# Three quarters of the x tiles loaded in transposed form, then loaded again in natural form

**Profiler page.** The page is one execution under the profiler, slowest core; times in us unless marked ns, Lnnn a source line. Parts: engine busy times, 40 slices in busy tenths (PEclk is TensorE's granted clock), DMA queues, the critical chain, the costliest instruction groups (busy, mean ns, idle before and its releaser), DMA issues.

```text
span 3123.8 us, 51838 instructions; the slowest of 8 cores (3098.3 to 3123.8 us)
## 1 busy us (share of the span) xinstructions
PE 3041.6 (97%) x20144; PEld 1905.1 (61%) x20144; DVE 1804.9 (58%) x2718; ACT 800.6 (26%) x1179; POOL 167.0 (5%) x306
## 2 busy tenths in 40 slices
PE   6999999999999999999999999999989989999998
PEld 6878874444444444444444444444468878878887
DVE  2352226667665676657665676656655564745655
ACT  2221102233333333333333332333310111110201
POOL 2000000000000000000000000000010011010100
PEclk9999999999999999999999999999999999999999
DMA  9611398884555435554455535554486876878865
GB/s 148 104 47 29 64 177 248 249 210 88 98 116 118 95 85 118 115 115 90 100 116 114 100 83 116 115 115 91 115 273 192 258 242 209 289 217 249 283 216 176
DMA packets 154095, 467.00 MB, mean 149 GB/s; under 512 B 11392, under 2 KB 94464, under 8 KB 118784
## 3 DMA queue, kind: packets, MB, share of 16 engines
q0 software_dynamic: 36832, 186.83, 33.0%
q1 hardware_dynamic: 114000, 264.26, 25.7%
q10 hardware_dynamic: 3024, 12.58, 1.2%
HBM read 482.67 MB, written 109.05 MB: 189 GB/s over the span
## 4 chain that ended last, share of the span: by engine, by line
PE 91%; DMA 5%; DVE 2%; issue 1%; ACT 0%; POOL 0%; DVEq 0%; SPq 0%; ACTq 0%; POOLq 0%
PE bA L508 28%; PE dp L656 23%; PE bC L508 14%; PE bB L508 7%; PE av L445 7%; PE zp L488 6%; PE tw L522 2%; DMA ar<-hid 1%; DMA wr<-w2p 1%; PE sc L399 1%; PE av L364 1%; DMA xs<-xk 1%; PE tp L386 1%; PE pja L364 1%; DMA atd<-atr 1%
## 5 line engine op out<-in xcount | busy, mean ns | idle before, releaser
L508 PE MATMUL bA<-yr,wraw 128*128 128x512 f16 x2048 | 483.8, 379 | 0.0
L656 PE MATMUL dp<-wr,ar 128*128 128x256 bf16 x3072 | 423.3, 275 | 33.6 <-DVE as L918 27.4
L1187 ACT ACTIVATE snap<-bA 128x512 f32<-128x512 f32 x384 | 229.6, 598 | 811.1 <-PE bA L508 806.4
L508 PEld LDWEIGHTS bA<-yr,wraw 128*128 128x128 bf16 x2048 | 200.3, 98 | 241.4 <-issue 0.2
L656 PEld LDWEIGHTS dp<-wr,ar 128*128 128x128 bf16 x3072 | 302.1, 99 | 72.9 <-issue 36.1
L656 PE MATMUL dp<-wt,as 128*128 128x256 bf16 x2048 | 309.8, 275 | 0.0
L900 DVE TENSOR_TENSOR wt<-wr 128x1024 bf16<-128x1024 bf16 x128 | 88.2, 689 | 286.4 <-DMA wr<-w2p 176.0
L445 PE MATMUL av<-pt,xs 128*128 128x256 bf16 x2048 | 241.4, 273 | 6.2 <-ACT pt L1120 3.5
L508 PE MATMUL bB<-yr,wraw 128*128 128x512 f16 x1024 | 241.9, 379 | 0.0
L1265 ACT ACTIVATE pp<-dp 128x512 f32<-128x512 f32 x95 | 56.8, 598 | 682.9 <-PE dp L656 680.0
L962 DVE TENSOR_TENSOR snap<-snap,bC 128x512 f32<-128x512 f32 x128 | 87.6, 685 | 231.5 <-PE bC L508 231.4
(11 more groups left out here) (167 smaller groups left out, 4104.2 us busy)
## 6 DMA issues: line engine op xcount, KB each, us to landing
wr<-w2p SPq DMA_DIRECT2D x124, 1024.0 KB, 7.0
wraw<-w1tp POOLq DMA_DIRECT2D x32, 1024.0 KB, 8.8
wraw<-w3tp POOLq DMA_DIRECT2D x32, 1024.0 KB, 12.7
trx<-w2ch POOLq DMA_DIRECT2D x32, 1024.0 KB, 11.1
hid<-hst SPq DMA_DIRECT2D x64, 512.0 KB, 11.6
w2p<-tr SPq DMA_DIRECT2D x32, 1024.0 KB, 19.7
ar<-hid SPq DMA_DIRECT2D x48, 512.0 KB, 9.0
zb<-bo POOLq DMA_DIRECT2D x16, 1024.0 KB, 11.4
```

The source lines that it names most:

```text
L508: mm = t.matmul(bank[:], wk(k), yk(k), start=(first and k == 0), stop=(last and k == 7), skip_group_check=True)
L656: mm = t.matmul(bank[bk][:, col:col + 256], lhs, rhs, start=(kg == 0 and c == 0 and col == 0), stop=(kg == 7 and c == 3), skip_group_check ...
L1187: s.activation(snap[q % 2][:, idx, :], bank[:], AF.Copy).then_inc(s_snap, 1)
```

**Starting point.**

| | us |
|---|---|
| three timed runs | 3119.0, 3503.48, 3386.36 |
| their median | 3386.36 |
| the profiled execution's own time | 3125.3 |
| its span on the slowest core (core 7) | 3123.8 |
| spans of the eight cores | 3098.3 to 3123.8 |
| TensorE busy in that span | 3041.6 (97%) |
| VectorE busy | 1804.9 (58%) |
| ScalarE busy | 800.6 (26%) |

**Reference program.**

```python
state = einsum('blh,hr->blr', x, Ws)
action = einsum('blh,hr->blr', x, Wa)
q = einsum('bir,bjr->bij', state, action) / 16      # causal
out = einsum('bij,bjh->bih', softmax(q), x)         # the values are x
attn = einsum('bih,ho->bio', out, Wo.T) + bo
x = layernorm(x + attn)
hidden = fwht(silu(x @ W1.T) * (x @ W3.T))
x = layernorm(x + hidden @ W2.T)
```

**Change tried.** There is a second input, `xt`: for the tiles of pairs 4 to 15 it holds the same numbers with the model dimension on the partitions, 16 blocks of 256 columns a pair. These twelve pairs are loaded from it in two halves each, into the places of their natural tiles in `xs`, and projected straight from there, with neither transposes nor copies. Once a pair has been projected, its natural tiles are loaded over it from `xk`. Pairs 0 to 3 go as before. The first pair is loaded as two whole tiles ahead of `wsa`, the mask behind the natural tiles of pairs 1 to 3. The product with the weights waits for the natural tiles.

```diff
@@ -71,8 +71,12 @@
 
 
 
+X_PAIRS = 4
+N_XG = 4 * X_PAIRS
+
+
 TG = {}
-_n = 64
+_n = N_XG
 for _p in PAIRS:
     for _g in range(t_groups(2 * _p)):
         for _i in range(2):
@@ -110,6 +114,7 @@
     nc = bass.Bass("TRN2", target_bir_lowering=False)
 
     d_xk = nc.dram_tensor("xk", [L, D], F32, kind="ExternalInput").ap()
+    d_xt = nc.dram_tensor("xt", [16 - X_PAIRS, 128, 4096], F32, kind="ExternalInput").ap()
     d_wsa = nc.dram_tensor("wsa", [128, 16, 512], F32, kind="ExternalInput").ap()
     d_wot = nc.dram_tensor("wot", [D, D], F32, kind="ExternalInput").ap()
     d_bo = nc.dram_tensor("bo", [1, D], F32, kind="ExternalInput").ap()
@@ -256,7 +261,7 @@
         s_cst2 = sem("s_cst2")
         s_mask = sem("s_mask")
         s_wsa = [sem(f"s_wsa{i}") for i in range(4)]
-        s_x0 = [sem(f"s_x0{i}") for i in range(4)]
+        s_xt = [[sem(f"s_xt{h}_{i}") for i in range(2)] for h in range(16 - X_PAIRS)]
         s_x = [sem(f"s_x{i}") for i in range(16)]
         s_tp = sem("s_tp")
         s_tpd = sem("s_tpd")
@@ -353,29 +358,37 @@
             def proj(G):
                 h, g = G // 4, G % 4
                 a_, s_ = pjx[h % 2]
-                t.wait_ge(s_tpd if G % 2 == 0 else s_tpa, G // 2 + 1)
+                if h < X_PAIRS:
+                    t.wait_ge(s_tpd if G % 2 == 0 else s_tpa, G // 2 + 1)
+                elif g % 2 == 0:
+                    t.wait_ge(s_xt[h - X_PAIRS][g // 2], 16)
                 if g == 0 and h >= 2:
                     t.wait_ge(s_pjev, 2 * (h - 1))
                 if h == 0:
                     t.wait_ge(s_wsa[g], 16)
+
+                def xt(k, w):
+                    if h < X_PAIRS:
+                        return xT[:, g, k * 256:k * 256 + w]
+                    c = ((4 * g + k) % 8) * 256
+                    return xs[:, 2 * h + g // 2, c:c + w]
+
                 for k in range(4):
                     kk = 4 * g + k
                     for m in range(2):
                         t.matmul(a_[:, m * 256:(m + 1) * 256], wsl(kk)[:, m * 128:(m + 1) * 128],
-                                 xT[:, G % 4, k * 256:(k + 1) * 256],
+                                 xt(k, 256),
                                  start=(kk == 0 and m == 0), stop=(kk == 15), skip_group_check=True)
                     for m in range(2):
                         mm = t.matmul(s_[:, m * 128:(m + 1) * 128],
                                       wsl(kk)[:, 256 + m * 128:256 + (m + 1) * 128],
-                                      xT[:, G % 4, k * 256:k * 256 + 128],
+                                      xt(k, 128),
                                       start=(kk == 0 and m == 0), stop=(kk == 15), skip_group_check=True)
                 mm.then_inc(s_prj, 1)
 
             def x_transposes(G):
                 h, g = G // 4, G % 4
-                if h == 0:
-                    t.wait_ge(s_x0[g], 16)
-                elif g == 0:
+                if g == 0:
                     t.wait_ge(s_x[h], 32)
                 if G >= 2:
                     t.wait_ge(s_tpd if G % 2 == 0 else s_tpa, G // 2)
@@ -414,9 +427,9 @@
                         G = TG[j, gg]
                         if gg == 0:
                             t.wait_ge(s_exp, SEQ_OF[j] + 1)
-                        if G in (64, 65):
-                            t.wait_ge(s_tpd if i == 0 else s_tpa, 32)
-                        elif G >= 68:
+                        if G in (N_XG, N_XG + 1):
+                            t.wait_ge(s_tpd if i == 0 else s_tpa, N_XG // 2)
+                        elif G >= N_XG + 4:
                             t.wait_ge(s_tpd if i == 0 else s_tpa, G // 2 - 1)
                         for b in range(min(8, 2 * (j + 1) - 8 * gg)):
                             kb = 8 * gg + b
@@ -431,6 +444,8 @@
 
                 def weights_ready(kb):
 
+                    if kb % 2 == 0:
+                        t.wait_ge(s_x[kb // 2], 32)
                     if kb % 8 == 0:
                         t.wait_ge(s_tpd, TG[2 * p, kb // 8] // 2 + 1)
                         t.wait_ge(s_tpa, TG[2 * p + 1, kb // 8] // 2 + 1)
@@ -458,7 +473,7 @@
 
             t.wait_ge(s_cst, 16)
             for G in range(65):
-                if G < 64:
+                if G < N_XG:
                     x_transposes(G)
                 if G >= 1:
                     proj(G - 1)
@@ -727,7 +742,8 @@
                         score(j, b)
 
             for G in range(0, 64, 2):
-                x_copy(G)
+                if G < N_XG:
+                    x_copy(G)
                 if G % 4 == 0 and G >= 4:
                     proj_out(G // 4 - 1)
                 if G in (12, 16):
@@ -1318,17 +1335,25 @@
         def _(g):
             g.dma_start(out=ident_bf[:], in_=d_ident).then_inc(s_cst, 16)
 
+            def x_rows(h):
+                for kt in (2 * h, 2 * h + 1):
+                    g.dma_start(out=xs[:, kt, :], in_=d_xk[kt * 128:(kt + 1) * 128, :]).then_inc(s_x[h], 16)
+
+            x_rows(0)
             for c in range(4):
-                g.dma_start(out=xs[:, 0:2, c * 512:(c + 1) * 512],
-                            in_=d_xk[0:256, c * 512:(c + 1) * 512].rearrange("(t p) d -> p t d", p=128)
-                            ).then_inc(s_x0[c], 16)
                 g.dma_start(out=(wsa0[:], wsa1[:], wsa2[:, 0:4, :], wsa2[:, 4:8, :])[c],
                             in_=d_wsa[:, 4 * c:4 * c + 4, :]).then_inc(s_wsa[c], 16)
+            for h in range(1, X_PAIRS):
+                x_rows(h)
             g.dma_start(out=mask_bf[:], in_=d_mask).then_inc(s_mask, 16)
-            for h in range(1, 16):
-                for tt in range(2):
-                    kt = 2 * h + tt
-                    g.dma_start(out=xs[:, kt, :], in_=d_xk[kt * 128:(kt + 1) * 128, :]).then_inc(s_x[h], 16)
+            for h in range(X_PAIRS, 16):
+                for i in range(2):
+                    g.dma_start(out=xs[:, 2 * h + i, :],
+                                in_=d_xt[h - X_PAIRS][:, 2048 * i:2048 * (i + 1)]
+                                ).then_inc(s_xt[h - X_PAIRS][i], 16)
+            for h in range(X_PAIRS, 16):
+                g.wait_ge(s_prj, 4 * h + 4)
+                x_rows(h)
             g.dma_start(out=ident_h[:], in_=d_ident).then_inc(s_cst2, 16)
 
 
@@ -1578,8 +1603,10 @@
         perm = np.concatenate([np.arange(t * 128, (t + 1) * 128) for t in own])
         permk = np.concatenate([np.arange(t * 128, (t + 1) * 128) for t in keys])
         perms.append((b, perm))
+        xk = np.ascontiguousarray(x[b][permk])
+        xt = xk[256 * X_PAIRS:].reshape(16 - X_PAIRS, 256, 16, 128).transpose(0, 3, 2, 1)
         in_maps.append({
-            "xk": np.ascontiguousarray(x[b][permk]),
+            "xk": xk, "xt": np.ascontiguousarray(xt).reshape(16 - X_PAIRS, 128, 4096),
             "wsa": wsa, "wot": WoT, "bo": bo,
             "w1tp": w1tp, "w3tp": w3tp, "w2ch": w2ch,
             "h128": H128, "ident": ident, "mask": mask_p[P],
```

**Predicted.** The prediction took the projection as bound by loads, the first attention pairs by stores landing beside reloads, and later stages by TensorE: 3119 us before plus 26 us behind gives 3145 us, range 3095 to 3175.

**After the run.**

| | before | changed |
|---|---|---|
| runs, median of all | 3236.07 us (5 runs) | 3328.56 us (5 runs) |
| lowest run | 3113.88 us | 3148.05 us |
| profiled execution's own time | 3125.3 us | 3148.05 us |
| spans of the eight cores | 3098.3 to 3123.8 us | 3129.6 to 3146.5 us |

The changed kernel is thus about 33 us slower: a small loss, under 2%, but a real one, for the interval lies wholly above 1.

What follows compares the result with a forecast made beforehand.

Steps and rivals of the forecast that it cites:

- the sign: Whole kernel: slower, 3145 us against 3119; chance 0.93 of staying within 2%, 0.05 slower and 0.02 faster by over 2%.
- the mechanism: First attention pairs: stores to atd land slowly beside the reloads, so 20 us ahead turns into about 26 behind.
- Projection bound by loads, done near 126 us, 20 us earlier: Opening stage: 5.3 us of TensorE work a pair against 6.2 us of loading, so projection ends near 126 us.
- Reloads fill the queues until 200 to 205 us: Behind the projection: 12.6 MB read again at 170 GB/s, 74 us of full queues, to about 200 to 205 us.
- A store about every 7 us, some ten landed before 203: First attention pairs: 20 us a store over three in flight, about 7 us between landings, some ten before 203.
- TensorE reaches the product of eviction 16 only there, at 203, which makes 26 us behind: End of the second attention pair: eviction 16 reached only at 203 us, against 177.2 before; about 26 us behind.
- 3119 + 26 = 3145 us, range 3095 to 3175: Whole kernel: the 26 us delay is carried to the end by later stages bound by TensorE, added to 3119.
- The rival that the stores get through and 20 us stay (3099 us): Attention stage: stores get through beside the reloads, the 20 us gain stays, 3099 us; no separate chance given.
- The slower rival, in which no store lands until the reloads are through and these hold up the transposed loads (about 3185 us): First attention pairs: six evictions stand where sixteen do in the main forecast, about 3185 us; no separate chance given.

**Why the sign and the mechanism held, and which terms were off.**

The main cause: 12.6 MB of x (as they land, in bf16), loaded a second time right behind the transposed loads, keep the DMA queues full from 125 to about 203 us. The attention stage needs those queues too. VectorE copies each finished product from PSUM into one of four buffers (an eviction), and a store of 128 KB must empty the buffer before it is used again. In that stretch the stores got one packet through for each packet of up to 4 KB of the reloads (401 and 400 in 10 us), so a store landed some 26 us after its issue instead of 1.8, one every 6.2 to 7.3 us, the four buffers stayed taken, and TensorE stood, busy for 1.44 us in the 10 from 140 on. Without the second load the kernel took 0.9936 of the time before; with it but without the stores of the first four pairs 0.9933; with both 1.0105. So the collision costs 53 us (33 + 20), and the shorter projection brings 20.

- *Projection bound by loads, done near 126 us, 20 us earlier.* It held: the next stage's first transposes came at 126.2 instead of 148.3 us, and with the second load left out the kernel was 20 us faster.
- *Reloads fill the queues until 200 to 205 us.* They did: the DMA share was 1.03 to 1.05 up to 200 us and 0.50 in the next 10.
- *A store about every 7 us, some ten landed before 203.* The evictions that waited came 6.2 to 7.3 us apart, and the tenth landing let eviction 14 go at 203.35. The 7 us had been taken as a landing of 20.0 us over three stores in flight, and no row showed that there were three. Here four were in flight and a landing took about 26 us; the quotient comes to nearly the same, in part by luck.
- *TensorE reaches the product of eviction 16 only there, at 203, which makes 26 us behind.* The wait was right, its size a little short. TensorE began that product at 204.18, once eviction 14 had freed its PSUM buffer, and was through with it only at 207.1, for it ran at the lower clock (granted 0.53 from 200 to 210 us; a group of six matmuls took 1.44 us where it takes 0.82 in the kernel before at a granted 1.00). The third pair began at 207.1 instead of 203, 30 us behind the kernel before and not 26.
- *3119 + 26 = 3145 us, range 3095 to 3175.* Here lies the step that failed: the first term. 3119 was the lowest of three timed runs of the kernel before, whose median was 3386.36 us, and the sum puts the distance from such a run to the median at nothing, without a reason. The five runs of the changed kernel took 3148.05, 3150.4, 3328.56, 3619.78 and 3733.27 us; their median, 3328.56, lies 180 us above the lowest and outside the range. The term that the change itself adds, 26 us, measured 33 on the ratio and 30 at the third pair. That the two lowest runs lie within 6 us of 3145 says that the account of the change was sound; it does not make the range right.
- *The rival that the stores get through and 20 us stay (3099 us).* It fell in the changed kernel, and it is what both runs without the collision show: 0.9936 and 0.9933 of 3112.88 us, about 3093 us.
- *The slower rival, in which no store lands until the reloads are through and these hold up the transposed loads (about 3185 us).* It fell on both counts: ten stores landed before 203.35, and the projection ended on time. Its 3185 was given without a sum.

That an earlier start is hardly worth anything in front of such a wait was shown with the second load added to the kernel before: its projection ended 23 us later than in the changed kernel, and its third attention pair began only 5 us later.

**What to carry to other kernels.**

When loads are moved behind others, ask which small transfers run in the stretch that they now fill, and count: their packets on each DMA engine, times the time of one packet of the big transfer, against what the buffers behind them can bridge. Here that is 17 packets (272 over 16 engines) times 0.38 us (95.6% of 16 engines for 10 us, over 400 packets), an estimate of 6.5 us a store. The median landing of a store in quiet stretches (1.8 us here) says nothing about it; a stretch where the same store meets a bulk load (20.0 us) does. If both must run together, smaller packets for the bulk transfer let the small one through: the reloads in 1 KB packets instead of 4 KB, with the same bytes, turned 33 us of loss into 6 us of gain. They did not give back all: the shorter projection alone was worth 20.

**What the runs showed of the hardware.**

In this trace two queues that both had work got equal numbers of packets from the DMA engines, whatever the packets held: 400 and 401 in 10 us, with 1.45 MB against 0.19 MB, and 400 and 402 with the second load added to the kernel before. With reloads in 1 KB packets the counts were 1294 and 1000; whether every engine then always had a store's packet at hand, the trace does not show. The Trainium skill, "DMA: Bandwidth & Descriptors", section "Queues, rings and completion order", says that each engine goes round robin between its queues, which agrees with this trace; it puts the unit at a whole packet of some 9 to 17 descriptors. If a store's 17 entries on an engine (272 packets over 16) and a load's 9 (with the early stores left out, 2805 packets for 10.18 MB from 130 to 190 us, thus 144 for a tile of 512 KB, over 16) each went as one unit, the counts would stand as 17 to 9; the trace counts one for one, and the measurement decides.

Cutting the reload's packets from 4 KB to 1 KB cost some rate. From 120 to 130 us, before the first store, the slowest core's queues moved 172 GB/s with the large packets and 152 GB/s with the small ones (167 to 172 and 140 to 152 over the eight cores). Beside stores, from 140 to 150 us, the two queues together moved 164 and 173 GB/s, but the reloads' own part fell from 1.45 to 1.25 MB, and from 210 to 220 us their queue still moved 0.64 MB, where in the changed kernel it moved nothing. It paid because nothing waited for the reloads and TensorE waited for the stores.

A stalled TensorE also lost its clock: in the two stretches from 140 to 160 us, in which it was busy for 1.44 and 2.93 us of 10, the granted clock was 0.50, that is 1.2 GHz, and what it did between two waits took up to 1.8 times as long (1.44 us for six matmuls against 0.82). With the stores of the first pairs left out it stayed at 1.00 over the same stretches.
